# First routing's row loop moved into the attention stage, and a third decay buffer in the mixing stage

### Which function is being tuned?

```python
h = concat(cls, tokenize(x))                  # 64 x 38 x 256
h = h + attention(layernorm(h))               # linear attention, one head of 64
# first routing and its experts:
x = layernorm(h)                              # "normalized rows"
gate_logits = einsum('bpd,de->bpe', x, W_gate)  # "gate scores", 8 experts
top_w, top_idx = top_k(gate_logits, 2)        # each token goes to two experts
h = h + sum_e combine[..., e] * expert_e(x)
# mixing (L1_attn), per sequence and head:
decay = exp(where(causal, gc[t] - gc[s], -inf))
att = qk * decay * lam_ts                     # qk, decay and level weights, elementwise
h = h + out_proj(norm((att @ v + D_res) * silu(z)))
h = h + second_routing_and_experts(layernorm(h))
```

### Which lines change?

In the first part the loop of `route` moves into `attend` for the first routing. In turn i VectorE also takes the moments of pair i - 1 and normalizes it, TensorE transposes it and, two turns behind, multiplies it with the gate; ScalarE copies the transposed rows and the scores; SyncE's queue writes the rows. The first `route` then starts with its chain of picks, and ScalarE splits the expert's weights after that chain's exponential. In the mixing stage there are three decay buffers in place of two, TensorE issues decay matmuls ahead of level matmuls, the high half of the next pair's transposed rows is copied by ScalarE, the blocks of attention are copied chunk by chunk, and `dtl_begin` moves behind the second group's values.

```diff
 # attend, VectorE
-            def turn(i, ahead):
+            def turn(i, k, z, front=True, routes=True):
+                if routes:
+                    v.wait_ge(added, 2 * i)
                 for half in range(2):
                     v.wait_ge(scores_ready, 2 * i + half + 1)
                     v.tensor_tensor(scoresT[:, half, :], ps_mix[half][0:R, 0:R], same[:, :], ALU.mult).then_inc(scores_masked, 1)
-                if ahead >= 2:
-                    front_moments(i + 2)
+                if routes:
+                    ins = route_moments(i - 1)
+                if front:
+                    ins = front_moments(i + 2)
+                ins.then_inc(moments_ready, 1)
+                inverse(i + 3, 0 if front else 2, 4 if routes else 2)
+                if routes:
+                    route_normed(i - 1, k, z)
+                if front:
                     v.wait_ge(turned_ready, 2 * i + 4)
                     front_normed(i + 2)
                 ...
+            def route_normed(i, k, z):
+                v.wait_ge(kept[z], 16 * k + 16)
+                for half in range(2):
+                    normalize(v, routed[:, z, half, :], hidden[:, 2 * i + half, :], mv[:, 2 + half, :],
+                              rstd[:, 2 + half:3 + half]).then_inc(routed_ready, 1)
 # attend, TensorE
                 for half in range(2):
+                    if gates:
+                        gate_of(i - 2, half)
+                    if not last:
+                        front_turn(i + 1, half)
                 ...
                 if not last:
                     front_qkv(i + 1)
+                if routes:
+                    route_turn(i - 1, z, gates)
                 for half in range(2):
                     pe.wait_ge(context_copied, 2 * i + half + 1)
                     pe.matmul(ps_out[half][0:R, 0:E], contextT[:, half, :], wo[:, :], start=True, stop=True).then_inc(out_ready, 1)
 # attend, SyncE: between the loads and the clearing
+            def keep(i, z):
+                sp.wait_ge(routed_ready, 2 * i + 2)
+                sp.dma_start(normed_rows.rearrange("(i t r) e -> i r t e", t=2, r=R)[i], routed[:, z, :, :]).then_inc(kept[z], 16)
 # route: loops of SyncE, TensorE, ScalarE and VectorE only
+            if scores_in is None:
 # route, ScalarE, behind the exponential
+            if scores_in is not None:
+                for part in range(SPLITS):
+                    split_part(part)
 # mix_sequences
-        decay = sb("decay", [R, 2, CHUNK * BOTH])
+        decay = sb("decay", [R, SLOTS_OF_DECAY, CHUNK * BOTH])     # SLOTS_OF_DECAY = 3
 # mix_sequences, ScalarE
-                    if n >= 2:
-                        act.wait_ge(att_ready, DC * i + n + 1)
-                    act.activation(decay[:, n % 2, 0:cols], ps_decays[n % 2][0:R, 0:cols], ACT.Exp).then_inc(decay_ready, 1)
-                act.wait_ge(att_ready, DC * (i + 1) + 2)
-                for g in range(2):
-                    for b in range(SPT):
-                        ins = act.activation(att_block[:, g, b], att[:, g], ACT.Copy, scale=seq_of[:, b * SEQ:b * SEQ + 1])
-                    ins.then_inc(block_by_act, 1)
+                    if n >= SLOTS_OF_DECAY:
+                        act.wait_ge(att_ready, DC * i + n - SLOTS_OF_DECAY + 3)
+                    act.activation(decay[:, n % SLOTS_OF_DECAY, 0:cols], ps_decays[n % 2][0:R, 0:cols], ACT.Exp).then_inc(decay_ready, 1)
+                    if n >= SLOTS_OF_DECAY:
+                        block_part(i, n - SLOTS_OF_DECAY)
+                    if n == 1 and not last:
+                        front_turned(i + 1)
+                for n in range(DC - SLOTS_OF_DECAY, DC):
+                    block_part(i, n)
 # mix_sequences, VectorE: the low half after qk, dtl_begin behind the second group's values
-                step(v.tensor_copy(normedT_hi[:, :, :], src))
-                if not last:
-                    dtl_begin(i + 1)
                 v.wait_ge(dt_copied, i + 1)
                 for g in range(GROUPS + 1):
                     ...
+                    if g == 1 and not last:
+                        dtl_begin(i + 1)
 # mix_sequences, TensorE (before: decays(n), levels(n) in turn, the front after n = 0,
 # query_keys and project_dtl after n = 1)
+                decays(0)
+                levels(0)
+                if not last:
+                    front(i + 1)
+                decays(1)
+                levels(1)
+                query_keys(i)
+                decays(2)
+                decays(3)
+                if not last:
+                    project_dtl(i + 1)
+                levels(2)
+                for n in range(4, DC):
+                    decays(n)
+                    levels(n - 1)
+                levels(DC - 1)
```

More of the change, by code:

```diff
@@ L407, in attend @@
         same = sb("at_same", [R, R])
[L408 to L411, removed]
+        gate = sb("at_gate", [128, KE, EXPERTS])
+        stats = sb("at_stats", [R, 4, 1, 6])
+        mv = sb("at_mv", [R, 4, 2])
+        std = sb("at_std", [R, 4])
+        rstd = sb("at_rstd", [R, 4])
+        routed = sb("at_routed", [R, 2, 2, E])
+        routedT = sb("at_routedT", [128, 2, KE, R])
         normed = sb("at_normed", [R, 2, E])
@@ L443, in attend @@
         added = space.sem("at_added")
+        routed_ready = space.sem("at_routed_ready")
+        routed_turned = space.sem("at_routed_turned")
+        routedT_ready = space.sem("at_routedT_ready")
+        gate_ready = space.sem("at_gate_ready")
+        scores_kept = space.sem("at_scores_kept")
+        kept = [space.sem(f"at_kept{z}") for z in range(2)]
         zeros_ready = space.sem("at_zeros_ready")
@@ L455, in _, with load_raw, clear @@
             sp.dma_start(wo[:, :], io["woT"]).then_inc(loaded, 16)
-            sp.wait_ge(zeros_ready, 1)
+            sp.dma_start(gate[:, :, :], io["gate0"].rearrange("(k p) n -> p k n", p=128)).then_inc(loaded, 16)
             whole = SPLITS * 128 * (zeros.shape[1] // E)
-            with sp.Fori(0, SPLITS) as c:
+            rest = to_clear[whole:].rearrange("(p s) e -> p (s e)", p=128)
+            def load_raw(c):
                 sp.wait_ge(raw_loaded, 16 * c + 16)
                 sp.dma_start(raw[:, bass.ds(c, 1), :, :], io["in_proj"].rearrange("(k p) (c n) -> c p k n", p=128, n=COLS)[c]).then_inc(raw_loaded, 16)
+            def clear(c):
                 sp.dma_start(to_clear[0:whole].rearrange("(c p s) e -> c p (s e)", p=128, c=SPLITS)[c], zeros[:, :]).then_inc(cleared, 16)
-            rest = to_clear[whole:].rearrange("(p s) e -> p (s e)", p=128)
+            def keep(i, z):
+                sp.wait_ge(routed_ready, 2 * i + 2)
+                sp.dma_start(normed_rows.rearrange("(i t r) e -> i r t e", t=2, r=R)[i], routed[:, z, :, :]).then_inc(kept[z], 16)
+            load_raw(0)
+            load_raw(1)
+            sp.wait_ge(zeros_ready, 1)
+            clear(0)
+            with sp.Fori(0, (SPLITS - 3) // 2) as k:
+                for z in range(2):
+                    load_raw(2 * k + z + 2)
+                    clear(2 * k + z + 1)
+                    keep(2 * k + z, z)
+            load_raw(SPLITS - 1)
+            for c in range(SPLITS - 2, SPLITS):
+                clear(c)
             sp.dma_start(rest, zeros[:, 0:rest.shape[1]]).then_inc(cleared, 16)
+            for i in range(SPLITS - 3, PAIRS):
+                keep(i, i % 2)
             sp.wait_ge(cleared, 16 * (SPLITS + 1))
+            for z in range(2):
+                sp.wait_ge(kept[z], 16 * (PAIRS // 2 + 2 - z))
         @block.gpsimd
@@ L513, in turn @@
                                     ALU.add).then_inc(added, 1)
+            for z in range(2):
+                v.sem_inc(kept[z], 16)
             v.wait_ge(same_step, 3)
-            front_moments(0)
+            front_moments(0).then_inc(moments_ready, 1)
+            inverse(1, 0, 2)
             front_normed(0)
-            front_moments(1)
+            front_moments(1).then_inc(moments_ready, 1)
+            inverse(2, 0, 2)
             v.wait_ge(turned_ready, 2)
             front_normed(1)
-            per_turn = 2 + 1
@@ L522, in _ @@
[L522 to L527, removed]
+            turn(0, 0, 0, routes=False)
+            per_turn = 2 * (4 + 1)
+            with v.Fori(0, (PAIRS - 3) // 2) as k:
+                step.enter(k, per_turn)
+                for z in range(2):
+                    turn(2 * k + z + 1, k, z)
+                step.leave((PAIRS - 3) // 2, per_turn)
@@ L529, in _ @@
+            for i in range(PAIRS - 2, PAIRS):
+                turn(i, (i - 1) // 2, (i - 1) % 2, front=False)
+            v.wait_ge(added, NT)
+            route_moments(PAIRS - 1).then_inc(moments_ready, 1)
+            inverse(PAIRS + 3, 2, 4)
+            route_normed(PAIRS - 1, (PAIRS - 1) // 2, (PAIRS - 1) % 2)
         @block.scalar
         def _(act):
-            def front_std(i):
-                act.wait_ge(moments_ready, 2 * i + 2)
```

(151 more changed lines are left out.)

81 lines of the change are left out of this document (50 added, 31 removed).

### Where does the old version spend its time?

The page is one execution under the profiler, slowest core; times in us unless marked ns, Lnnn a source line. Parts: engine busy times, 40 slices in busy tenths (PEclk is TensorE's granted clock), DMA queues, the critical chain, the costliest instruction groups (busy, mean ns, idle before and its releaser), DMA issues. The chain is left out here.

```text
span 1913.1 us, 37763 instructions
## 1 busy us (share of the span) xinstructions
PE 1635.5 (85%) x11654; PEld 1425.3 (75%) x11654; DVE 1335.0 (70%) x3579; ACT 855.0 (45%) x2192; POOL 468.3 (24%) x620
## 2 busy tenths in 40 slices
PE   6988569999956989899899898998993389996998
PEld 5766459999955678687786786777862278886998
DVE  6845656666637787887887878878763747774877
ACT  3444354544425475564754755647631343331111
POOL 2433233334222021010110110101000345552343
PEclk9988569999987899998899998998985579998999
DMA  3355223223112012021121120211104123322222
GB/s 120 109 186 179 94 71 131 92 89 127 56 50 47 24 33 57 13 43 32 31 50 25 32 57 14 42 36 28 35 18 139 42 90 112 112 89 57 61 77 58
DMA packets 122926, 132.06 MB, mean 69 GB/s; under 512 B 56484, under 2 KB 103680, under 8 KB 121660
## 3 DMA queue, kind: packets, MB, share of 16 engines
q1 hardware_dynamic: 92578, 71.26, 13.2%
q0 software_dynamic: 23168, 51.22, 9.4%
q10 hardware_dynamic: 7108, 8.70, 1.4%
HBM read 81.75 MB, written 40.18 MB: 64 GB/s over the span
## 5 line engine op out<-in xcount | busy, mean ns | idle before, releaser
L1801 DVE SCALAR_TENSOR_TENSOR mx_xs<-mx_padded,mx_taps,mx_xs 128x228 f32<-128x228 f32 x594 | 233.5, 453 | 21.4 <-ACT mx_xs L1650 18.8
L1303 PE MATMUL x_ps_up<-x_rowsT_hi,x_up_hi 128*128 128x256 f32 (+1 forms) x668 | 195.2, 292 | 9.8 <-issue 4.6
L1303 PE MATMUL x_ps_up<-x_rowsT_lo,x_up_hi 128*128 128x256 f32 (+1 forms) x668 | 190.6, 285 | 0.0
L1303 PE MATMUL x_ps_up<-x_rowsT_hi,x_up_lo 128*128 128x256 f32 (+1 forms) x668 | 190.3, 285 | 0.0
L1991 PE MATMUL mx_ps_out<-w_out,mx_zs 128*114 128x256 f32 x704 | 175.4, 392 | 3.8 <-DVE mx_zs L1875 3.8
L1982 PE MATMUL mx_ps_fm<-mx_att_block,mx_vals 114*64 114x114 f32 x1408 | 166.0, 391 | 10.7 <-DVE mx_vals L1861 10.2
L1587 POOL TENSOR_TENSOR mx_mark<-mx_mark 1x1 f32<-1x1 f32 x11 | 2.4, 215 | 669.4 <-DVE mx_index L1697 586.6
L1991 PEld LDWEIGHTS mx_ps_out<-w_out,mx_zs 128*114 128x114 f32 x704 | 119.1, 179 | 56.1 <-issue 27.9
L1314 PE MATMUL x_ps_down<-x_down_hi,x_inner_hi 128*128 128x256 f32 (+1 forms) x518 | 153.2, 296 | 4.5 <-DVE x_inner_lo L1257 2.8
L1676 ACT ACTIVATE mx_y<-mx_zs 128x456 f32<-128x456 f32 x88 | 50.2, 581 | 232.3 <-DVE mx_zs L1875 232.3
L1216 ACT ACTIVATE x_act_out<-x_ps_up,x_up_bias 128x256 f32<-128x256 f32 x184 | 87.6, 476 | 144.6 <-PE x_ps_up L1303 144.6
(11 more groups left out here) (340 smaller groups left out, 4820.3 us busy)
## 6 DMA issues: line engine op xcount, KB each, us to landing
expert_rows<-x_result SPq DMA_DIRECT2D x48, 256.0 KB, 2.3
expert_rows<-at_zeros SPq DMA_DIRECT2D x9, 1024.0 KB, 7.9
mx_att_block<-mx_att SPq DMA_DIRECT2D x198, 45.1 KB
tk_patches<-in_patches SPq DMA_DIRECT2D x22, 342.0 KB
x_up_raw<-in_w_in POOLq DMA_DIRECT2D x7, 1024.0 KB
x_down_raw<-in_w_out POOLq DMA_DIRECT2D x7, 1024.0 KB
normed_rows<-r_normed_half SPq DMA_DIRECT2D x22, 228.0 KB
lam_rows<-mx_level_parts SPq DMA_DIRECT2D x22, 228.0 KB
```

What stands on the lines that cost most here:

```text
L1303: ins = pe.matmul(out, wt[p][:, u, k, m * 128:m * 128 + w], xt[:, k, :], start=(k == 0 and c == 0), stop=(k == KE - 1 and c == 2))
L1801: v.scalar_tensor_tensor(dst, padded[:, n % RING, :, c:c + SEQ], taps[:, n, c:c + 1], dst, ALU.mult, ALU.add).then_inc(conv_step if c < TA ...
```

### How long did it take before?

| what | before |
|---|---|
| time, median of 3 runs | 1919.89 us |
| the profiled execution's own time | 1914.75 us |
| its span | 1913.1 us |
| TensorE matmul busy, share of the span | 1635.5 us, 85% |
| VectorE busy | 1335.0 us, 70% |
| ScalarE busy | 855.0 us, 45% |
| 95 to 160 us (end of tokenize, attention): TensorE, VectorE, ScalarE busy of 65 us | 55.5, 34.6, 32.8 us |
| 160 to 213 us (end of attention, routing's loop): of 53 us | 38.3, 27.5, 18.3 us |
| 860 to 1420 us (mixing only): of 560 us | 517.8, 443.0, 321.6 us |

### What was expected?

Both changed stages, routing and mixing, were taken to lie wholly on the path to the end: 1919.9 - 25 (routing) - 28 (mixing) = 1867 us, given as 1870 for the late weights' split; range 1853 to 1893 us.

### What happened to the run time?

Faster: a run takes 2.3% less time than it did.

| what | before | after |
|---|---|---|
| time, median (range) of 4 runs each | 1919.64 us (1919.26 to 1921.37) | 1876.22 us (1874.62 to 1877.1) |
| ratio, 95% interval | 1 | 0.9771 [0.9754, 0.9788] |
| the profiled execution's own time; its span | 1914.75; 1913.1 us | 1877.1; 1875.3 us |
| TensorE, VectorE, ScalarE busy | 1635.5, 1335.0, 855.0 us | 1617.8, 1322.8, 875.7 us |

What follows compares the result with a forecast made beforehand.

Steps and rivals of the forecast that it cites:

- Three waits of 0.7 us for the Exp, 2.1 us a turn: Mixing: two decay buffers make VectorE wait 0.72 us for the Exp ahead of a weighing, three times per turn.
- The rest of the mixing part, 0.7 us a turn, sum 28 us for the stage: Mixing: `dtl_begin` 1.4 us, cast 0.5, less 1.2 for block copies; with the waits 2.8 us for some 10 turns.
- Attention takes the loop over for 17 + 6 us, so 25 us are gained: Routing's 48 us loop goes; attention pays 17 us over 10 turns, 6 us for the last pair's tail and stores.
- The term per turn: Attention: a routed pair adds 1.9 us of VectorE work to a turn, of which 1.7 us lengthens it.
- The stores that were feared behind the clearing writes: Attention: row stores queue, normalization waits, turn grows to about 10 us; with finer copies about 1925 us; slower given 0.04.
- The weights' split "may hold its end by some us": End of routing: the split now comes late and may delay it; the reason for saying 1870 rather than 1867 us.

Runs made afterwards that it cites:

- GpSimd held back: The changed kernel with GpSimd's split of the first expert's weights held until VectorE's chain of small picks is over: 1873.23 us.
- both waits gone: The changed kernel with GpSimd's split held until the small picks are over and ScalarE's wait for the store of `hidden` moved behind its scaling: 1870.03 us.

### Why was the prediction right, and where it erred?

**The main cause.** The kernel is 43.4 us faster, and nearly all of that is the mixing part's: a mixing turn's chunks (five rounds of decay, weighing and product) went from 16.33 to 12.87 us, 3.46 us a turn, some 37 us in 11 turns. With the mixing part alone the kernel took 1880.5 us, 38.6 us less than the kernel beside it; with the routing part alone 1915.3 us, 3.8 us less: nearly all that it gained at attention it lost again, in the picks and in the mixing stage. Within the mixing part, taking back the third decay buffer alone cost 23.6 us (1899.8 us) and put the chunks at 15.12 us: the buffer is worth 2.25 us of a turn, the new order 1.21 us.

**Three waits of 0.7 us for the Exp, 2.1 us a turn: right.** With two buffers in the otherwise changed kernel VectorE waited 2.06 us a turn for ScalarE's Exp; with three, no longer.

**The rest of the mixing part, 0.7 us a turn, sum 28 us for the stage: too small.** The terms were 1.4 us for `dtl_begin`, 0.5 for the cast, less 1.2 for the later copies of the blocks; 1.21 us was measured for all of them together, not one by one, and with the buffer that makes 3.46 us a turn rather than 2.8. The block copies take part of this back, but less than was put in: in one turn the first heads wait 0.47 us for them. With the mixing part alone its stage became 38.4 us shorter (869.76 to 831.34).

**Attention takes the loop over for 17 + 6 us, so 25 us are gained: nearly right.** From the start of attention to the first pick 23.1 us were gained; in four runs of the same attention code in which TensorE's clock rose sooner it was 27. Attention's own loop grew by 18.9 us (66.1 to 85.1, forecast 17), and its end took 6.8 us up to the first pick (forecast 6). But the 17 was met by luck. The term per turn was too large, 1.7 us: an even turn grew by 1.04 us, from 5.44 to 6.48, which is 7.3 us in the seven of them. VectorE's added work, four operations of moments and two of normalization, is some 1.9 us as forecast, but 0.8 to 1.0 us of it fell into VectorE's wait for the output product, which shrank from 1.58 to 0.62 or 0.80 us. The rest came at the two ends: the first two turns take 10.2 and 7.7 us in place of 6.2 and 5.4, in part because TensorE ran at its lower clock for longer there, and the last two, short before, take 4.7 us more. The forecast also passed over the clock of the loop that went: from 181.5 to 226.5 us, nearly all of it, TensorE's granted clock was 0.50, the lower level, while the turns that now do its work run at 1.00 (136 to 193 us). What that is worth was not measured. The stores that were feared behind the clearing writes held nothing up: 6.48 us is far from 10.

**The weights' split "may hold its end by some us": seen, but undersized.** The forecast kept 3 us for it; the chain of picks takes 7.9 us more. ScalarE now splits its half behind the chain's exponential, so GpSimd's half runs beside VectorE's smallest operations: an 8-column copy takes 0.65 us, and 0.17 us with GpSimd held back. That is about 6 us (the small picks took 22.19 us, and 15.95 with GpSimd held back); the other 2 are ScalarE's scaling, which waits for the store of `hidden` to land. So the split did not end the stage late, as the forecast had it; it slowed the chain beside it. The second wait covers the first: with GpSimd alone held back the time stayed within the measurement's uncertainty, and with both waits gone the chain was back at 31.44 us (31.89 before the change), though only some 4 us of it reached the experts. The Trainium skill, "SBUF — State Buffer", section on the two separate sides, says that GpSimd and one pair of VectorE's ports share a lock, which a VectorE operation needs in a two-port mode or, beside a GpSimd operation that reads SBUF, with two inputs in SBUF, and that whoever comes second blocks for the whole instruction of the other. The trace agrees: the slowed operations of 8 columns or fewer, 0.60 to 0.83 us, end 0.02 to 0.03 us behind a step of GpSimd's split, and a step of the split takes 2.21 in place of 0.90 us when VectorE's operations beside it are large.

**What no step had: the place of VectorE's code.** The prediction priced each stage by its own work. But the routing part also puts VectorE's mixing loop 36 instructions further on in its code, and that costs 1.69 us in the projections of each of nine turns, 15.2 us; the first and the last turn do not have it. VectorE halts 2.07 us or a little more at the first instruction of a turn, the taps come late, and TensorE waits twice for ScalarE's taps where it waited once: 16 waits and 18.7 us, against 8 and 9.4, in eight turns. Instruction fetches grew from 37 packets to 83. With the routing part alone, the mixing stage, unchanged in every line, took 20.6 us longer; with 44 idle instructions ahead of the loop in the changed kernel, halt and fetches went, and the time fell from 1876.2 to 1858.2 us. Within a turn of the changed kernel fetches fall some 20, 145 and 272 instructions into the loop, the last two 127 apart, so I read it thus: the loop of some 290 instructions lies over three blocks of 8 KB in the kernel before and over four in the changed one, and three stay resident while four do not; moved on by 44 more it lies over three again. How the blocks lie is inferred from the places of the fetches; that the place is the cause is shown. The Trainium skill, "Runtime: NRT & Kernel Launch", section on instruction fetch, says that a taken branch out of the window of two loaded blocks forces a fetch before execution goes on, a stall. The trace agrees on the stall, 2.07 us at the loop's branch, and differs on the blocks: its packets are of 8 KB where the page gives 16 KiB.

So the forecast time, 1870 us, came within 7 us by errors that partly cancel, and that is luck: the routing part, forecast to gain 25 us, gained 3.8 alone, and the mixing part, forecast to gain 28, gained 38.6. Between the spans of the two profiled executions the kernel gained 37.8 us, 12 less than the 50 that were forecast: the mixing part's own gain was 10.4 us larger (38.4 against 28), the code's place took 15.5 us of it back (846.83 us for the mixing stage, against 831.34 with the mixing part alone), the picks took 4.9 us more than was kept for them, and attention and the loop gained 2.1 us less. The median times, 43.4 us apart, are nearer to the forecast than the spans, since the profiled execution of the kernel before ran 4.9 us below that kernel's median. The routing part's own stages gained 15 us, and its effect on the code's place spent them.

### What carries over to other kernels?

Before a wait between engines is attacked, count what one more buffer takes away by the waits in the trace; that gave 2.1 us a turn, and 2.25 were measured. When a change adds or removes instructions on an engine, look in every later loop of that engine for an "issue" pause at the loop's first instruction and for more instruction packets: a stage that the change does not touch can become slower, and a few idle instructions ahead of the loop can mend it. When one wait is removed and the time stays, look at which row ends the idle time now: in the chain of picks a second wait ended 2 us behind the first.

### What did the runs show of the hardware?

A loop of 289 instructions whose parts are fetched in every turn cost 2.07 to 2.35 us of VectorE's time a turn, and 1.69 us of the stage's. The same loop 44 instructions further on ran with no fetch at all.

Beside a step of GpSimd's split most of VectorE's small operations last until that step ends. In the changed kernel an undisturbed step takes 0.90 us; the next one, from 214.97 on, ends at 215.70, and the 8-column copy that begins beside it ends at 215.73:

```profile
214.12 0.90 POOL L1200 TENSOR_TENSOR x_up_lo<-r_up_raw,x_up_hi 128x340 fp32r<-128x340 f32 x1 [8.73 <-ACT x_down_hi L1188]
214.97 0.73 POOL L1207 TENSOR_TENSOR x_down_lo<-r_down_raw,x_down_hi 128x256 fp32r<-128x256 f32 x1
```

```profile
215.08 0.65 DVE L1098 COPY r_ends<-r_count 114x8 f32<-114x8 f32 x1
```

Not every operation is held up: beside the same split a reduction of 176 columns took its 0.34 us as ever, and so did an operation of 176 columns with one input in PSUM, while one with both inputs in SBUF took 0.93 us in place of 0.34. The kernel before had paid already, in routing's loop: beside GpSimd's split the two normalizations of a pair took 1.54 us, and 0.73 elsewhere.

Attention's start varied with TensorE's granted clock. Windows of 10 us there (busy time of TensorE's matmuls, its weight loads, VectorE, ScalarE and GpSimd; TensorE's granted clock; DMA share; GB/s), before, after, and after with the loop moved by 44 instructions:

```profile
115.00:125.00 10.00, 9.78 (x62) 7.97 (x60) 3.95 (x18) 3.45 (x14) 0.00 (x0) 0.77 0.88 280
125.00:135.00 10.00, 9.87 (x75) 8.19 (x75) 6.29 (x26) 6.27 (x20) 4.70 (x2) 1.00 0.84 302
```

```profile
115.00:125.00 10.00, 9.94 (x43) 8.15 (x44) 3.63 (x18) 3.08 (x12) 0.00 (x0) 0.50 0.72 213
125.00:135.00 10.00, 10.00 (x44) 8.26 (x42) 4.25 (x17) 3.17 (x10) 2.38 (x1) 0.50 0.33 135
```

```profile
115.00:125.00 10.00, 10.00 (x46) 8.28 (x44) 3.35 (x14) 2.54 (x11) 0.00 (x0) 0.50 0.76 246
125.00:135.00 10.00, 9.76 (x66) 8.03 (x67) 5.35 (x22) 5.25 (x17) 2.40 (x1) 0.93 0.19 77
```

TensorE starts at the lower level, 1.2 GHz, after a stretch with little matmul work (1.1 of the 10 us from 105 to 115 us in the kernel before and in the changed one). It stays there 10.2 us in the kernel before, 27.3 us in the changed one and 17.1 us in the one with the moved loop; from the start of attention to the first pick it takes 91.8 us in the two runs with 27.3, and 87.7 to 87.9 us in the four others of the same attention, with 17.1 or 20.5. Why the rise comes at different times was not tried and stays open; 4 of the 20.7 us between the spans of the changed kernel and of the one with the moved loop go with it, and 15.75 lie in the mixing stage.
